# A causal attention and channel-mix layer: the second FFN product in fp32 from the squared keys, and two buffers for the exponentials of the first keys

### What is the reference?

```python
def reference(L0_attn_x, ...):
    def _L0_attn_ref(x, Wq, bq, Wk, bk, Wv, bv, Wo, bo, token_positions):
        B, S, D = x.shape                              # 32, 512, 256; 16 heads of 16
        Q = x @ Wq.T + bq
        K = x @ Wk.T + bk
        V = x @ Wv.T + bv
        Q, K, V = (split_heads(Q), split_heads(K), split_heads(V))
        Q = _rope(Q, pos)
        K = _rope(K, pos)
        scores = jnp.einsum('bhqd,bhkd->bhqk', Q, K) * scale
        scores = jnp.where(causal, scores, NEG_INF)
        weights = jax.nn.softmax(scores, axis=-1)
        attn = jnp.einsum('bhqk,bhkd->bhqd', weights, V)
        concat = attn.transpose(0, 2, 1, 3).reshape(B, S, D)
        return concat @ Wo.T + bo

    def _L0_ffn_ref(x, W_r, W_k, W_v, mu_r, mu_k):
        x_prev = jnp.concatenate([jnp.zeros((B, 1, C), x.dtype), x[:, :-1, :]], axis=1)
        xr = mu_r * x + (1.0 - mu_r) * x_prev
        xk = mu_k * x + (1.0 - mu_k) * x_prev
        r = jax.nn.sigmoid(jnp.einsum('btc,dc->btd', xr, W_r))
        k = jnp.einsum('btc,dc->btd', xk, W_k)
        k_act = jnp.square(jax.nn.relu(k))
        return r * jnp.einsum('btc,dc->btd', k_act, W_v)

    xn = _layernorm(x, axis=-1)
    return x + _L0_attn_ref(xn, ...) + _L0_ffn_ref(xn, ...)
```

### What does the change do?

The FFN's second product `F` takes the squared keys `relu_k` in fp32 and its weight `half_c` in fp32, in one matmul per chunk and token tile instead of three (`exact_tokens`). The steps `ksq_hi` (ScalarE) and `ksq_lo` (VectorE or GpSimd) and the low part of the weight are gone, and with them the tiles `ga_hi` and `ga_lo` and one tile of the weight. `p_first`, the exponentials of the first tile of keys, exists twice and alternates by group, so its exponentials wait for the product of two groups earlier. `rot` is no tile of its own any more, it lies in the low half of `parts`; the low parts of q and k have a semaphore each, and `bv_wide` lies in `rec`. All places in `AT` are new, and `HELPED` shares the elementwise steps out anew. In the diff the table is cut to some of its lines.

```diff
--- before.py
+++ after.py
@@ -35,182 +35,178 @@
-WEIGHTS = ("q", "k", "v", "f", "f_prev", "r", "r_prev", "c", "o")
-HALVED = {"c": 0.5}
+WEIGHTS = ("q", "k", "v", "f", "f_prev", "r", "r_prev", "o", "c")
...
-    "rope_add_q": [75, 161, 393, 839],
-    "rope_add_k": [115, 238, 619, 984],
-    "split_q": [79, 165, 468, 851],
-    "split_q_lo": [97, 177, 505, 912],
-    "split_k": [122, 271, 642, 1010],
-    "split_k_lo": [132, 298, 646, 1023],
...
-    "square": [113, 207, 681, 1251],
-    "ksq_hi": [118, 274, 844, 1257],
-    "ksq_lo": [143, 277, 849, 1379],
...
-    "load_y": [175, 398, 1119, 1405],
...
-    "y_gate": [227, 688, 1253, 1472],
...
-    "K0": [72, 190, 497, 842],
-    "K0+": [80, 193, 504, 854],
-    "K1": [74, 123, 639, 1113],
-    "K1+": [96, 155, 644, 1118],
...
-    "F0": [206, 461, 1029, 1432],
-    "F0+": [211, 466, 1032, 1453],
-    "F1": [152, 367, 1019, 1429],
-    "F1+": [166, 370, 1024, 1437],
...
-    "center": [24, 25, 27, 29, 90, 84, 95, 98, 187, 167, 168, 205, 578, 672, 674, 671],
...
-    "sum": [442, 572, 774, 906, 1114, 1212, 1397, 1433],
-    "num": [462, 470, 576, 615, 796, 807, 944, 980, 1089, 1121, 1218, 1258, 1377, 1386, 1436, 1445],
...
+    "rope_add_q": [74, 152, 382, 844],
+    "rope_add_k": [113, 210, 667, 975],
+    "split_q": [77, 172, 449, 847],
+    "split_q_lo": [89, 182, 639, 888],
+    "split_k": [122, 225, 672, 1006],
+    "split_k_lo": [127, 279, 703, 1019],
...
+    "square": [141, 238, 676, 1370],
...
+    "load_y": [49, 184, 1092, 1307],
...
+    "y_gate": [216, 622, 1193, 1442],
...
+    "K0": [75, 209, 493, 843],
+    "K0+": [85, 213, 500, 850],
+    "K1": [79, 192, 633, 1108],
+    "K1+": [92, 199, 638, 1112],
...
+    "F0": [181, 458, 721, 1423],
+    "F0+": [188, 462, 723, 1434],
+    "F1": [177, 362, 715, 1421],
+    "F1+": [197, 366, 728, 1432],
...
+    "center": [23, 24, 26, 28, 87, 93, 86, 96, 166, 178, 183, 185, 577, 578, 584, 609],
...
+    "sum": [436, 565, 837, 908, 1073, 1209, 1368, 1424],
+    "num": [460, 468, 623, 635, 815, 824, 945, 970, 1082, 1110, 1215, 1254, 1374, 1386, 1425, 1431],
...
-    "w_hi": [31, 39, 44, 49, 55, 63, 82, 120, 126],
-    "w_lo": [34, 45, 54, 58, 61, 85, 89, 129, 170],
...
-    "wide": [14],
...
-    "mul_KB": [108, 213, 586, 948],
...
+    "w_hi": [19, 30, 38, 45, 59, 70, 90, 97, 102],
+    "w_lo": [33, 44, 51, 56, 72, 94, 98, 180],
...
+    "wide": [132],
...
+    "mul_KB": [101, 201, 662, 947],
...
 HELPED = {
     "blank_q": (0, 1),
     "blank_k": (0,),
-    "center": (5, 6, 9, 10, 12, 13, 14),
-    "mul_QA": (1,),
+    "center": (6, 12, 13, 14, 15),
+    "mul_QA": (0,),
     "mul_QB": (0, 3),
     "mul_KA": (0,),
-    "mul_KB": (0,),
-    "normalize": (0, 1, 3, 6, 7),
+    "mul_KB": (0, 1, 2),
+    "normalize": (0, 1, 2, 3, 6, 7),
     "rope_add_q": (0, 1, 3),
-    "rope_add_k": (),
-    "split_q_lo": (0, 1, 2, 3),
-    "split_k_lo": (0, 2),
-    "ksq_lo": (0, 2),
-    "y_gate": (1, 3),
-    "attn_lo": (0, 2, 3, 4, 5, 6, 7),
+    "rope_add_k": (2,),
+    "split_q_lo": (0,),
+    "split_k_lo": (0, 1, 2),
+    "y_gate": (),
+    "attn_lo": (3, 4, 5, 6, 7),
 }
 
 
@@ -277,7 +273,9 @@
 
         weights = {}
         for name in WEIGHTS:
-            weights[name] = [sb(f"w{name}_{part}", [P, DC, D], F32R) for part in ("hi", "lo")]
+            if name != "c":
+                weights[name] = [sb(f"w{name}_{part}", [P, DC, D], F32R) for part in ("hi", "lo")]
+        half_c = sb("half_c", [P, DC, D])
         small_sb, trig_sb = sb("small_sb", [P, 10]), sb("trig_sb", [P, 2, S])
         bias_q, bias_k, mur_sb, muk_sb, bv_rows = (small_sb[:, 2 * i:2 * i + 2] for i in range(5))
         cos_sb, sin_sb = trig_sb[:, 0, :], trig_sb[:, 1, :]
@@ -291,18 +289,20 @@
         q_stack = [sb(f"q_stack{i}", [P, SLOTS, S], F32R) for i in range(2)]
         k_stack = [sb(f"k_stack{i}", [P, SLOTS, S], F32R) for i in range(2)]
 
-        p_first = sb("p_first", [P, GH, S])
+        p_first = [sb(f"p_first{i}", [P, GH, S]) for i in range(2)]
         p_second = sb("p_second", [P, GH, S - P])
         p_third = sb("p_third", [P, GH, S - 2 * P])
         p_last = sb("p_last", [P, GH, S - 3 * P])
-        p_of = (p_first, p_second, p_third, p_last)
+
+        def p_of(group, kt):
+            return (p_first[group % 2], p_second, p_third, p_last)[kt]
 
         def raw_of(name):
             return raw_weight(LOADED.index(name[0]))
 
         def raw_weight(i):
 
-            raw = (p_first if i < 4 else p_second)[:, :, :].rearrange("p h t -> p (h t)")
+            raw = (p_first[0] if i < 4 else p_second)[:, :, :].rearrange("p h t -> p (h t)")
             return raw[:, DC * D * (i % 4):DC * D * (i % 4) + DC * D]
 
         v_sb = sb("v_sb", [P, 2, TT * H * VROW + 32 - VROW])
@@ -321,15 +321,17 @@
         stats, mv = sb("stats", [P, TT, 6]), sb("mv", [P, TT, 2])
         veps, rstd, minus_mean, shift = (sb(n, [P, TT]) for n in ("veps", "rstd", "minus_mean", "shift"))
         xa_hi, xa_lo = sb("xa_hi", [P, 2, DC, S + 1], F32R), sb("xa_lo", [P, 2, DC, S + 1], F32R)
-        ga_hi, ga_lo = sb("ga_hi", [P, DC, S], F32R), sb("ga_lo", [P, DC, S], F32R)
         act_sb = sb("act_sb", [P, DC * S])
         r_sb = act_sb[:, :].rearrange("p (a d) -> p a d", a=TT)
         relu_k = sb("relu_k", [P, DC, S])
-        rot, tmp = sb("rot", [P, 2, S]), sb("tmp", [P, 2, S])
+        tmp = sb("tmp", [P, 2, S])
         parts = [sb(f"parts_{letter}", [P, 2, 2, S], F32R) for letter in "qk"]
+
+        def rot(i):
+            return parts[i][:, 1, :, :].bitcast(F32)
         y = [sb(f"y{i}", [P, TT, D]) for i in range(2)]
 
-        bv_wide = act_sb[:, 0:DC * P].rearrange("p (c t) -> p c t", c=DC)
+        bv_wide = rec[:, :, 0:P]
 
         w_in = [sem(f"w_in_{name}") for name in LOADED]
         w_hi, w_lo, small_in, trig_in, bo_in = (sem(n) for n in ("w_hi", "w_lo", "small_in", "trig_in", "bo_in"))
@@ -355,8 +357,9 @@
         xn_hi = [sem(f"xn_hi{c}") for c in range(DC)]
         low_read = [free[f"T{c}"] for c in range(DC)]
         rope_products = [sem(f"rope_products{h}") for h in range(2)]
-        rope_done, qk_hi, qk_lo = sem("rope_done"), sem("qk_hi"), sem("qk_lo")
-        ksq, ksq_hi, ksq_lo = sem("ksq"), sem("ksq_hi"), sem("ksq_lo")
+        rope_done, qk_hi = sem("rope_done"), sem("qk_hi")
+        qk_lo = [sem(f"qk_lo_{letter}") for letter in "qk"]
+        ksq = sem("ksq")
         CONSTS = 6
 
         def exp_view(group, u):
@@ -382,29 +385,25 @@
                 eng.wait_ge(trig_in, 16)
             if 2 * n + i:
 
-                eng.wait_ge(qk_hi, 2 * n + i)
-                eng.wait_ge(qk_lo, 2 * n + i)
-            engine.tensor_tensor(rot[:, h, :], tmp[:, h, :], cos_sb, ALU.mult)
+                eng.wait_ge(rope_done, 2 * n + i)
+            if n:
+
+                eng.wait_ge((q_loaded, k_loaded)[i], LOADS * n)
+            engine.tensor_tensor(rot(i)[:, h, :], tmp[:, h, :], cos_sb, ALU.mult)
             engine.tensor_tensor(tmp[:, h, :], tmp[:, h, :], sin_sb, ALU.mult).then_inc(rope_products[h], 1)
 
         def rope_add(eng, engine, n, i):
 
             for h in range(2):
                 eng.wait_ge(rope_products[h], 2 * n + i + 1)
-            engine.tensor_tensor(rot[:, 0, :], rot[:, 0, :], tmp[:, 1, :], ALU.subtract)
-            engine.tensor_tensor(rot[:, 1, :], rot[:, 1, :], tmp[:, 0, :], ALU.add).then_inc(rope_done, 1)
+            engine.tensor_tensor(rot(i)[:, 0, :], rot(i)[:, 0, :], tmp[:, 1, :], ALU.subtract)
+            engine.tensor_tensor(rot(i)[:, 1, :], rot(i)[:, 1, :], tmp[:, 0, :], ALU.add).then_inc(rope_done, 1)
 
         def split_lo(eng, engine, n, i):
 
             eng.wait_ge(qk_hi, 2 * n + i + 1)
-            engine.tensor_tensor(parts[i][:, 1, :, :], rot[:, :, :], parts[i][:, 0, :, :].bitcast(F32),
-                                 ALU.subtract).then_inc(qk_lo, 1)
-
-        def squared_lo(eng, engine, n):
-
-            eng.wait_ge(ksq_hi, n + 1)
-            engine.tensor_tensor(ga_lo[:, :, :], relu_k[:, :, :], ga_hi[:, :, :].bitcast(F32),
-                                 ALU.subtract).then_inc(ksq_lo, 1)
+            engine.tensor_tensor(parts[i][:, 1, :, :], rot(i), parts[i][:, 0, :, :].bitcast(F32),
+                                 ALU.subtract).then_inc(qk_lo[i], 1)
 
         def gate(eng, engine, n):
 
@@ -434,7 +433,7 @@
                 engine.memset(k_stack[k][:, :, :].bitcast(F32), 1.0).then_inc(blank_k[k], 1)
 
         SHARED = ("blank_q", "blank_k", "mul_QA", "mul_QB", "mul_KA", "mul_KB", "rope_add_q", "rope_add_k",
-                  "split_q_lo", "split_k_lo", "ksq_lo", "y_gate", "normalize", "attn_lo")
+                  "split_q_lo", "split_k_lo", "y_gate", "normalize", "attn_lo")
 
         def shared_step(eng, engine, name, k):
             if name in ("blank_q", "blank_k"):
@@ -445,8 +444,6 @@
                 rope_add(eng, engine, k, "qk".index(name[-1]))
             elif name in ("split_q_lo", "split_k_lo"):
                 split_lo(eng, engine, k, "qk".index(name[6]))
```

(175 more changed lines are left out.)

64 lines of the change are left out of this document (removed), and 88 rows, old and new, of the table AT.

### What does the profiler show before the change?

One profiled execution on the slowest core, in us unless ns is written; L12 is line 12 of the kernel. 1 busy time (PEld: TensorE's weight loads), 2 busy tenths in 40 slices (PEclk: granted clock), 3 DMA queues, 4 the chain that ended last, 5 costly groups with the idle time before them and its releaser, 6 DMA issues.

```text
span 245.6 us, 5372 instructions; the slowest of 8 cores (244.3 to 245.6 us)
## 1 busy us (share of the span) xinstructions
PE 238.4 (97%) x1840; PEld 164.5 (67%) x1840; DVE 198.2 (81%) x662; ACT 155.5 (63%) x319; POOL 123.0 (50%) x132
## 2 busy tenths in 40 slices
PE   5999999999999999999999999999999999997997
PEld 2488988877767566556977765768475576554754
DVE  7887989898689998978976989989889999820253
ACT  2584952644868586777846596777737879886020
POOL 5132126499969643795141343497522393676000
PEclk9999999999999999999999999999999999999999
DMA  6871939605970420129970123459813035024522
GB/s 134 251 170 43 237 97 216 155 8 126 226 169 5 130 50 1 46 58 223 206 137 1 28 68 91 129 120 207 161 27 111 5 91 141 3 54 126 110 75 88
DMA packets 18651, 26.57 MB, mean 108 GB/s; under 512 B 3648, under 2 KB 10432, under 8 KB 18624
## 3 DMA queue, kind: packets, MB, share of 16 engines
q1 hardware_dynamic: 18480, 26.22, 45.7%
q10 hardware_dynamic: 144, 0.01, 0.0%
HBM read 8.79 MB, written 2.36 MB: 45 GB/s over the span
## 4 chain that ended last, share of the span: by engine, by line
PE 71%; DVE 15%; POOL 4%; issue 3%; DMA 3%; ACT 2%; SPq 1%; DVEq 0%; POOLq 0%
PE ring_ps L592 19%; PE av_ps L676 13%; PE ring_ps L580 12%; PE ring_ps L660 10%; PE ring_ps L643 9%; DVE ring_ps L857 5%; PE av_ps L687 5%; DMA rec<-rscratch 3%; PE ring_ps L711 2%; DVE k_stack L434 1%; POOL rstd L967 1%; PE ring_ps L703 1%; ACT x_in L758 1%; DVE stats L895 1%; DVE mx L857 1%
## 5 line engine op out<-in xcount | busy, mean ns | idle before, releaser
L857 DVE CUSTOM_DVE_ANT_0 ring_ps<-ring_ps,causal 128x128 f32<-128x128 f32 (+3 forms) x256 | 117.7, 519 | 12.0 <-PE ring_ps L643 10.9
L643 PE MATMUL ring_ps<-k_stack,q_stack 62*128 62x256 f32 (+2 forms) x256 | 53.8, 355 | 0.2
L660 PE MATMUL ring_ps<-q_stack,k_stack 64*128 64x256 f32 (+2 forms) x256 | 52.2, 354 | 0.2 <-DVE mx L857 0.2
L660 PEld LDWEIGHTS ring_ps<-q_stack,k_stack 64*128 64x128 f32 x256 | 32.4, 185 | 15.9 <-issue 7.0
L643 PEld LDWEIGHTS ring_ps<-k_stack,q_stack 62*128 62x128 f32 x256 | 32.1, 185 | 13.0 <-DVE mx L857 5.0
L734 ACT ACTIVATE p_first<-ring_ps 128x512 f32<-128x512 f32 x64 | 34.3, 602 | 6.5 <-PE ring_ps L660 5.8
L857 DVE DVE_READ_ACCUMULATOR2_ANT mx<- 128x1 f32 x256 | 35.5, 139 | 0.0
L734 ACT ACTIVATE p_second<-ring_ps 128x384 f32<-128x384 f32 x64 | 27.9, 493 | 4.3 <-PE ring_ps L660 4.3
L387 POOL TENSOR_TENSOR rot<-tmp,trig_sb 128x512 f32<-128x512 f32 x11 | 15.0, 1363 | 21.1 <-ACT tmp L777 13.1
L974 POOL TENSOR_SCALAR_AFFINE_SELECT p_second<-p_second 128x512 f32<-128x512 f32 x16 | 10.4, 647 | 26.6 <-ACT p_second L734 26.6
L687 PE MATMUL av_ps<-causal 128*128 128x512 bf16 x76 | 20.7, 423 | 2.5 <-POOL xa_lo L955 2.5
(11 more groups left out here) (146 smaller groups left out, 594.9 us busy)
## 6 DMA issues: line engine op xcount, KB each, us to landing
q_stack<-parts_q SPq DMA_DIRECT2D x24, 256.0 KB, 4.1
k_stack<-parts_k SPq DMA_DIRECT2D x24, 256.0 KB, 5.7
x_in<-in_x SPq DMA_DIRECT2D x8, 256.0 KB, 3.5
y<-in_x SPq DMA_DIRECT2D x4, 512.0 KB, 4.6
num<-av_sb SPq DMA_DIRECT2D x32, 64.0 KB, 2.3
rec<-rscratch SPq DMA_DIRECT2D x4, 512.0 KB, 5.6
out_x<-y SPq DMA_DIRECT2D x8, 256.0 KB, 2.5
trig_sb<-in_trig SPq DMA_DIRECT2D x1, 512.0 KB, 7.9
```

The lines of the kernel that those rows point to most:

```text
L643: last = nc.tensor.matmul(bank[:, 2 * P * a:2 * P * a + keys], q_stack[n % 2][rows, slot, P * qt:P * qt + P], k_stack[n % 2][rows, slot, 0 ...
L660: last = nc.tensor.matmul(exp_view(group, u)[:, h, :], k_stack[n % 2][rows, slot, P * kt:P * kt + P], q_stack[n % 2][rows, slot, q0:S], st ...
L857: last = nc.vector.tensor_tensor_reduce(out=bank[:, col:col + keys], in0=bank[:, col:col + keys], in1=causal[:, S - keys:S], scale=1.0, sc ...
```

### How fast was the old version?

| | before |
|---|---|
| median of 3 executions | 247.76 us (247.5 to 248.08) |
| the profiled execution | 247.18 us |
| its span (slowest core) | 245.6 us; the cores 244.3 to 245.6 |
| granted TensorE clock | 1.0 of full speed on every core |
| TensorE matmuls busy | 238.4 us, 97%, 1840 records |
| VectorE busy | 198.2 us, 81% |
| ScalarE busy | 155.5 us, 63% |
| GpSimd busy | 123.0 us, 50% |

### Faster or slower?

New time over old: 1.0323, so slower.

The kernel after took 255.6 and 255.99 us in the two executions in which no die was disturbed, against 247.5 to 248.08 us before: the ratio is 1.0323, with a 95% interval of 1.0289 to 1.0358. It is slower by about 8 us. The forecast was 246.8 us, in a range up to 250.0 us.

The account below looks back on a forecast made before the run. TensorE was taken to bound most of the kernel (busy 238.4 of 245.6 us), with VectorE pacing the start. The terms +1.6 - 1.8 - 0.7 gave about -0.9 us, so 246.8 us, range 243.8 to 250.0.

Parts of the forecast that it names:

- the fp32 product: TensorE, second FFN product: one fp32 product about 0.46 us against 0.36 us for three; 3.2 us more work, about 1.6 us paid.
- the low parts that go: Starting chain on VectorE, first batch: low parts of the weight (0.63 us) and squared keys (1.14 us) removed, saving 1.8 us.
- the product moved out of the way: Start of the kernel: leaving F out ahead of the first maxima saves its 0.75 us, counted as -0.7 us.
- The first batch's share: First batch's part of the 3.2 us extra TensorE work: expected to hide in the VectorE-paced stretch of maxima.
- the last batch's: Last batch's part of the 3.2 us extra TensorE work: expected to hide in the tail, where the chain waits for a DMA.
- The strongest way to a slower kernel: TensorE saturated in later batches, all 3.2 us arriving, start held by other VectorE work: 250.5 us; chance of slower overall 0.37.
- The second buffer: First keys' exponentials on ScalarE: worth little, as 5.8 of 6.5 us waited before them was for score products.

### Why was the prediction wrong?

**The main cause is a place in the table that the prediction did not read.** Its sum was +1.6 us for the fp32 product, -1.8 us for the low parts that go and -0.7 us for the product moved out of the way; every other move of the new table stood in it at nothing. But the new table also moved the high part of the first query weight ahead of the normalisation. That makes its low part on VectorE ready while VectorE still clears the query stack for 3.47 us, and GpSimd's small multiply for the layer norm (the shift), 0.20 us before, then takes 3.68 us on six of eight cores (on a seventh the GpSimd step ahead of it, `rstd`, takes 5.60 us in place of 1.02). Putting that one step back in the new kernel brought the time from 255.8 to 250.4 us; moving it forward in the old kernel raised 247.8 to 254.0 us, in one execution. This is about 5.4 of the 8 us.

**How the hold works, as far as the traces show.** GpSimd ran freely inside the clearing where nothing ready stood behind it, on all eight cores before; it was shut out where the two-input instruction behind the clearing was ready, until that instruction had run. With the low part (`wq_lo`) moved ahead of the clearing, no such hold over 0.5 us was left. Three executions had the early high part and the low part behind the clearing: the new kernel, the old one with that step moved, and the new one with idle products in TensorE's gap. On each of their 24 cores the first GpSimd step that started 0.03 us or more behind the end of the high part was held (19 cores); on the other 5 neither step started that late. The closest pair: the high part ended at 8.31 us on both cores, and a shift that started at 8.34 us was held, one that started at 8.33 us was not; this is one pair, and the profile's times of GpSimd are rough. The Trainium skill, "SBUF — State Buffer", section "SBUF: two separate sides", says that VectorE and GpSimd share a pair of ports as an exclusive lock, held for a whole instruction, and that a VectorE instruction with two SBUF inputs takes it against a GpSimd one that reads SBUF. The trace agrees on who contends. By the same section the one of the two that starts first has the pair. Here the trace differs, and it decides: by the profile the shift had started at 8.33 us, 3.0 us ahead of `wq_lo` at 11.33 us, and was the one shut out. That the claim is made when the VectorE instruction becomes ready fits all 24 cores; whether a ready instruction with one input would do the same was not tried.

**The clock made it worse.** With the shift late, TensorE stood still from 9.16 to 12.70 us on the slowest core, and its granted clock was 0.50, the 1.2 GHz level, from 12 us, and back at 1.00 by 19 us. The core was 6.4 us behind an unheld one at the first attention product, of which 3.5 us are the late shift. With idle products in the gap the clock stayed at 1.00 on the cores with a late shift, and they reached that point 1.3 us sooner (means of 80.3 and 81.6 us), although on two of the three the idle products outlasted the gap. So at least 1.3 us are the clock; what makes up the rest is not separated. The Trainium skill, "TensorE: Matmul & The Clock Gate", section "What's actually happening", calls the throttled state the default that activity releases; the trace agrees, with 0.50 behind the gap and 1.00 on the core without it.

**Right: the cost of the fp32 product.** The forecast was 0.46 us for one fp32 product against 0.36 us for three split ones, and 1.6 us in the end, as a part hides. After the change 12 records took 2.86 us from the first start to the last end, with 0.38 us for the last one: 2.48 us over 11 starts is 0.225 us for a half, 0.45 us for a product. The product alone, in the old order, moved the fastest core from 244.3 to 246.2 us, so 1.9 us. The first batch's share did hide: on core 7 the first attention product was copied at 76.54 us, against 76.59 before. But the last batch's did not all hide: that core was 1.2 us behind at the last copy (225.53 against 224.33 us) and 1.6 us at the end (246.2 against 244.6 us).

```profile
43.93 2.86 PE L600 MATMUL ring_ps<-half_c,relu_k 128*128 128x256 f32 x12
```

**Wrong: the 2.5 us to be saved in the start.** The prediction took 1.8 us for low parts that leave the chain and 0.7 us for the product moved out of the way. It took the length of these pieces for what they cost; TensorE next to them hardly waited. On core 1 before, it stood still once between 24 and 48 us, for the low part of the squared keys:

```profile
38.89 0.38 PE L592 MATMUL ring_ps<-wc_hi,ga_lo 128*128 128x256 f32 x1 [0.19 <-DVE ga_lo L406]
...
24.00:48.00 24.00, 23.81 (x156) 1.00 0.76 171
```

By the starts of the products (38.42 and 38.89 us, against 0.12 us from one to the next) the wait is 0.35 us at most. With the product alone in fp32, and both low parts gone, the chain of core 1 runs through TensorE's own products from 24.9 to 47.7 us; the score products behind them started at 47.17 us in place of 47.35, and the first attention product was copied at 76.56 us, against 76.58. The one core of the new kernel that was not held copied it at 75.79 us, against 76.62 us: 0.8 us. That gain did not reach the end: with the first weight's high part put back, the fastest core of the new kernel took 246.4 us, and the old order with the same fp32 product 246.2 us.

**The strongest way to a slower kernel** was seen as all 3.2 us of fp32 work arriving, at 250.5 us. Not the product but the order went that way, and further. Without the held shift the new kernel is at 250.4 us, but it comes near that figure by luck: 1.9 us is the product; the rest comes with cores that spread from 246.5 to 248.9 us, where the cause was not found. With the product alone in the old order the cores spread as well (246.2 to 247.9 and 246.2 to 249.3 us), against 244.3 to 245.6 us before. A copy held for 2.6 us by GpSimd's rotation on three of them was one candidate; with it out of the way the spread stayed.

**The second buffer** of the exponentials was priced at about nothing. ScalarE still waits before them for score products alone (11.0 of 11.0 us), which agrees; the buffer was not tried by itself.

### What carries over to other kernels?

When a change comes with a new order, read the order of each engine in the first 20 us as closely as the new instruction: a step moved ahead on ScalarE can make a VectorE instruction ready, and that can shut out GpSimd on the critical path. Keep no two-input VectorE instruction ready behind a long one while GpSimd has a short step that all wait for. Where cores of one execution differ, compare the fastest with the slowest at the same instructions; the one core that escaped showed the cause here.

### What did the hardware show?

- A GpSimd instruction of 0.20 us took 3.68 us, although the VectorE instruction that shuts it out began 3.0 us after it did. What decided was whether the input that this VectorE instruction waits for was done when the GpSimd one started, on 24 of 24 cores.
- The hold goes the other way as well: a pair of VectorE copies of 0.35 us took 2.58 us when it started 0.11 us behind a GpSimd instruction with two inputs, and it ended at 36.49 us, behind the end of the next such instruction (36.41 us) and not between the two.
- A standstill of TensorE of 3.54 us was followed by several microseconds at half clock on the slowest core; on one whose gap was filled the clock stayed at 1.00.
